# A bias sent through the second feed-forward matrix: partial sums on VectorE instead of eight products on TensorE

**Profiler page.** The page is one execution under the profiler, slowest core; times in us unless marked ns, Lnnn a source line. Parts: engine busy times, 40 slices in busy tenths (PEclk is TensorE's granted clock), DMA queues, the critical chain, the costliest instruction groups (busy, mean ns, idle before and its releaser), DMA issues.

```text
span 77.9 us, 1106 instructions; the slowest of 8 cores (77.0 to 77.9 us)
## 1 busy us (share of the span) xinstructions
PE 72.0 (92%) x376; PEld 57.3 (74%) x376; DVE 54.5 (70%) x115; ACT 41.0 (53%) x62; POOL 40.5 (52%) x58
## 2 busy tenths in 40 slices
PE   4999999999999999999999999999999999999600
PEld 4963444443787699989698888888889999999500
DVE  0000069999889979999889999998778096666540
ACT  6000002344499999996929598999274004433320
POOL 3000007899999905214453197560099998544420
PEclk9999999999999999999999999999999999999999
DMA  0799999999930079690000000000009991017211
GB/s 2 251 287 266 366 269 279 300 307 217 311 147 0 0 111 158 104 171 3 4 0 0 0 0 0 8 4 0 0 10 171 166 172 23 8 61 272 71 67 67
DMA packets 4854, 9.07 MB, mean 116 GB/s; under 512 B 368, under 2 KB 3184, under 8 KB 4848
## 3 DMA queue, kind: packets, MB, share of 16 engines
q1 hardware_dynamic: 2736, 6.90, 29.0%
q0 software_dynamic: 2112, 2.10, 18.7%
HBM read 5.85 MB, written 1.05 MB: 89 GB/s over the span
## 4 chain that ended last, share of the span: by engine, by line
PE 69%; POOL 11%; issue 7%; DVE 7%; ACT 2%; POOLq 1%; DVEq 0%
PE ps L241 65%; POOL k_tok L726 6%; POOL qk_pre L716 4%; DVE qk_max L546 3%; DVE qk_pre L541 2%; PE ps L321 2%; PE ps L291 2%; ACT q_t L466 1%; POOLq L35 1%; POOL rstd L772 1%; DVE stats L657 1%; DVE xs L655 1%; DVE xs L665 1%; ACT m L461 0%; POOL shift L777 0%
## 5 line engine op out<-in xcount | busy, mean ns | idle before, releaser
L716 POOL TENSOR_TENSOR qk_pre<-qk_pre,qk_max 128x512 f32<-128x512 f32 x8 | 9.4, 1182 | 11.3 <-DVE qk_max L546 11.3
L241 PE MATMUL ps<-w2q,h_hi 128*128 128x256 f32 x64 | 14.6, 276 | 0.0
L241 PE MATMUL ps<-w2q,h_lo 128*128 128x256 f32 x64 | 14.6, 276 | 0.0
L426 ACT ACTIVATE qk_exp<-qk_pre 128x512 f32<-128x512 f32 x8 | 5.1, 632 | 15.9 <-POOL qk_pre L716 15.7
L541 DVE TENSOR_TENSOR qk_pre<-ps,bqk_rows 128x512 f32<-128x512 f32 x8 | 5.5, 683 | 10.5 <-PE ps L241 10.4
L749 POOL TENSOR_TENSOR h_lo<-qk_pre,h_hi 128x512 fp32r<-128x512 f32 x8 | 11.2, 1811 | 1.9 <-ACT qk_pre L489 1.9
L241 PEld LDWEIGHTS ps<-w2q,h_hi 128*128 128x128 f32 x64 | 12.0, 188 | 0.0
L241 PEld LDWEIGHTS ps<-w2q,h_lo 128*128 128x128 f32 x64 | 12.0, 188 | 0.0
L494 ACT ACTIVATE xs<-xs,shift,rstd 128x256 f32<-128x256 f32 x7 | 4.2, 604 | 11.0 <-POOL shift L777 11.0
L241 PE MATMUL ps<-x_hi,w1q 128*128 128x512 f32 x32 | 9.9, 400 | 0.0
L241 PE MATMUL ps<-x_lo,w1q 128*128 128x512 f32 x32 | 9.6, 391 | 0.0
(11 more groups left out here) (76 smaller groups left out, 131.6 us busy)
## 6 DMA issues: line engine op xcount, KB each, us to landing
w<-w_t SPq DMA_DIRECT2D x4, 512.0 KB, 12.5
xs<-bo_b_rows POOLq DMA_DIRECT2D x4, 512.0 KB, 5.7
xs<-x SPq DMA_DIRECT2D x2, 512.0 KB, 11.9
lead_sb<-lead_second SPq DMA_DIRECT2D x1, 512.0 KB, 5.8
xt_second<-x_second SPq DMA_DIRECT2D x1, 512.0 KB, 7.2
wvo<-wvo_t SPq DMA_DIRECT2D x1, 512.0 KB, 13.1
out<-xs SPq DMA_DIRECT2D x1, 512.0 KB, 2.7
out<-xs SPq DMA_DIRECT2D x4, 128.0 KB, 1.8
```

What stands on the lines that cost most here:

```text
L241: return nc.tensor.matmul(dst, lhs, rhs, start=start, stop=stop)
L426: nc.scalar.activation(qk_exp[b][:, j, :], qk_pre[:, j, :], ACT.Exp).then_inc(exp_done, 1)
L716: nc.gpsimd.tensor_tensor(heads(qk_pre[:, j, :]), heads(qk_pre[:, j, :]), qk_max[:, j, :].unsqueeze(2).to_broadcast([P, 2 * HEADS, HD]), A ...
```

**Starting point.**

- time, median of 3 runs: 79.78 us (79.73 to 89.68)
- profiled execution: its time: 79.69 us
- its span, slowest core (all cores 77.0 to 77.9): 77.9 us
- TensorE busy: 72.0 us, 92%
- VectorE busy: 54.5 us, 70%
- ScalarE busy: 41.0 us, 53%
- GpSimd busy: 40.5 us, 52%

**Reference program.**

```python
def block(x):                                    # x: 16 x 512 x 256, f32
    q_kern, k_kern = exp(q - max(q)), exp(k - max(k))      # per head, 16 heads of 16
    y = q_kern @ (k_kern^T v) / (q_kern . sum(k_kern) + 1e-6)
    x = layernorm(x + y @ Wo.T + bo)             # x1
    h = relu(x @ quant(W1).T + b1)               # quant: -1, 0 or 1; h: 1024 wide
    return layernorm(x + h @ quant(W2).T + b2)
```

**Modification.** VectorE multiplies each odd chunk of W2 (128 rows of 256) by its column of b1 and sums the four in `b1w2`, one operation behind each odd chunk of the second batch. TensorE sums `b1w2` over the partitions with one product by ones, after the first output tile, into the upper half of bank 7. The b2 row is then added to x1 by eight GpSimd operations, behind all of its chunk work, instead of by two accumulating transfers. The second batch's output tiles use the banks of the first layer.

```diff
-        b1_hi = sb("b1_hi", [P, NF // 2, P], F32R)
-        b1_lo = sb("b1_lo", [P, NF // 2, P], F32R)
+        b1w2 = sb("b1w2", [P, D])
...
-        F2 = (0, 1, 6, 7)
-        B1W2 = 0
+        F2 = [(0, 1, 6, 7), F1]
+        B1W2 = 7
...
             def b1_through_w2():
-                pe.wait_ge(b1_set, 3)
-                pe.wait_ge(w_quant, 4)
-                pe.wait_ge(x1lo_ready, ND)
-                for i in range(NF // 2):
-                    for part in (b1_hi, b1_lo):
-                        last = mm(ps[:, B1W2, 0:D], part[:, i, :], w2q[:, 2 * i + 1, :],
-                                  i == 0 and part is b1_hi, i == NF // 2 - 1 and part is b1_lo)
-                last.then_inc(b1w2_done, 1)
+                pe.wait_ge(b1w2_part, NF // 2)
+                pe.wait_ge(x1lo_ready, ND * NB)
+                mm(ps[:, B1W2, D:2 * D], ones[:, :], b1w2[:, :], True, True).then_inc(b1w2_done, 1)
 
             def ffn2(b, j):
                 if b == 0:
-                    if j == 0:
+                    pe.wait_ge(x1lo_ready, ND * NB)
+                    if F2[b][j] == B1W2:
                         pe.wait_ge(b2_ready, 1)
-                    pe.wait_ge(x1lo_ready, ND * NB)
                 else:
-                    pe.wait_ge(r2_done, j + 1)
+                    f = NF - NH + j
+                    pe.wait_ge(hlo_ready[1] if unbiased(f) else h_ready, chunks_before(1, f) + 1)
...
             for f in range(2, NF):
-                if f == NF // 2:
-                    b1_through_w2()
                 ffn1(1, (f,))
             for b in range(NB):
                 for j in range(NJ):
                     ffn2(b, j)
+                    if (b, j) == (0, 0):
+                        b1_through_w2()
...
+            def b1_times_w2(f):
+                dve.wait_ge(w_quant, 4)
+                i = f // 2
+                w = w2q[:, f, :].bitcast(F32)
+                if i == 0:
+                    nc.vector.tensor_scalar(b1w2[:, :], w, b1_col[:, f:f + 1], None, ALU.mult).then_inc(b1w2_part, 1)
+                else:
+                    dve.wait_ge(b1w2_part, i)
+                    nc.vector.scalar_tensor_tensor(b1w2[:, :], w, b1_col[:, f:f + 1], b1w2[:, :], ALU.mult,
+                                                   ALU.add).then_inc(b1w2_part, 1)
...
             def residual2(b, j):
                 n = NJ * b + j
-                dve.wait_ge(s_x1b2[b], 16)
+                dve.wait_ge(x1_biased, n + 1)
...
             for f in range(1, NF, 2):
                 h_parts(1, f)
-                if f == NF // 2 - 1:
-                    b2_row()
+                b1_times_w2(f)
+            b2_row()
...
-            def x1_plus_b2(b):
+            def x1_plus_b2(b, j):
                 pool.wait_ge(b2_ready, 1)
                 pool.wait_ge(x1t_done, ND * b + ND)
-                nc.gpsimd.dma_start(xs[b][:, :, :], on_all_tiles(bo_b2_rows[:, 1, :]), accum_op=ALU.add).then_inc(s_x1b2[b], 16)
+                nc.gpsimd.tensor_tensor(xs[b][:, j, :], xs[b][:, j, :], bo_b2_rows[:, 1, :], ALU.add).then_inc(x1_biased, 1)
...
-            b1_high()
             rstd_1(0, 0)
             rstd_1(0, 1)
-            b1_low()
             rstd_1(1, 0)
             rstd_1(1, 1)
             for f in range(0, NF, 2):
                 h_low(0, f)
-            x1_plus_b2(0)
-            x1_plus_b2(1)
             for f in range(0, NF, 2):
                 h_low(1, f)
+            for b in range(NB):
+                for j in range(NJ):
+                    x1_plus_b2(b, j)
             for b in range(NB):
                 for j in range(NJ):
                     rstd_2(b, j)
```

More of the change, by code:

```diff
@@ L124, in attention_ffn_block @@
         s_xbo = [sem(f"s_xbo{b}") for b in range(NB)]
-        s_x1b2 = [sem(f"s_x1b2{b}") for b in range(NB)]
+        x1_biased = sem("x1_biased")
         s_out = sem("s_out")
@@ L170, in attention_ffn_block @@
         b1_set = sem("b1_set")
+        b1w2_part = sem("b1w2_part")
         b1w2_done = sem("b1w2_done")
@@ L368, in ffn2 @@
                     for part in (h_hi, h_lo):
-                        last = mm(ps[:, F2[j], 0:D], part[b][:, f, j * P:(j + 1) * P], w2q[:, f, :],
+                        last = mm(ps[:, F2[b][j], 0:D], part[b][:, f, j * P:(j + 1) * P], w2q[:, f, :],
                                   f == 0 and part is h_hi, f == NF - 1 and part is h_lo)
@@ L648, in b2_row @@
                 dve.wait_ge(b1w2_done, 1)
-                nc.vector.tensor_tensor(bo_b2_rows[:, 1, :], ps[:, B1W2, 0:D], bo_b2_rows[:, 1, :], ALU.add).then_inc(b2_ready, 1)
+                nc.vector.tensor_tensor(bo_b2_rows[:, 1, :], ps[:, B1W2, D:2 * D], bo_b2_rows[:, 1, :], ALU.add).then_inc(b2_ready, 1)
             def residual2(b, j):
                 n = NJ * b + j
-                dve.wait_ge(s_x1b2[b], 16)
+                dve.wait_ge(x1_biased, n + 1)
                 dve.wait_ge(f2_done, n + 1)
-                nc.vector.tensor_tensor(xs[b][:, j, :], ps[:, F2[j], 0:D], xs[b][:, j, :], ALU.add).then_inc(r2_done, 1)
+                nc.vector.tensor_tensor(xs[b][:, j, :], ps[:, F2[b][j], 0:D], xs[b][:, j, :], ALU.add).then_inc(r2_done, 1)
                 dve.wait_ge(r2_done, n + 1)
@@ L754, in b1_negative @@
                 nc.gpsimd.tensor_scalar(b1_neg[:, :], b1_col, -1.0, None, ALU.mult).then_inc(b1_set, 1)
[L756 to L768, removed]
             def rstd_2(b, j):
```

**Predicted.** TensorE was taken to bound the kernel from 45.8 us to its last product. Its terms, -0.95 for removed products, +0.45 for the product by ones and +0.35 of wait, gave -0.15 us: 79.65 us, range 79.0 to 80.4.

**After the run.** The kernel now needs 0.67% more time.

The kernel became slightly slower: the ratio of after to before, over 23 runs of each, is 1.0067, 95% interval 1.005 to 1.0084, so +0.53 us (0.40 to 0.67) on 79.79 us. Within 2% it is "the same", and it lies inside the forecast range of 79.0 to 80.4 us, but it moved the other way than forecast, which was -0.15 us. (The plain median after is 88.77 us, because more of its runs fell into a state where one die is granted a lower TensorE clock; all ratios here leave such runs out, and the undisturbed ones after lie between 79.86 and 80.53 us.)

A forecast was written before the change was run, and what follows sets the result against it.

The forecast's parts named there:

- The eight products go, 0.95 us.: On TensorE ahead of the second layer: the eight products of b1 with W2 are removed, saving 0.95 us.
- The product by ones costs 0.45 us.: On TensorE: one added product of 128x256 f32 with ones, two overlapping records, 0.45 us for both.
- VectorE's added operations take 0.42 us each, the last one ends near 59.8 us, and TensorE waits 0.3 to 0.4 us.: Behind each odd chunk VectorE adds 0.42 us, just level with TensorE, which waits after the first output tile from 59.5.
- GpSimd's additions and the later stores stay off the path.: GpSimd's eight additions at 0.73 us end near 66.9, backlog gone by seventh tile; first store near 71.2, before the last.
- The strongest way to slower: VectorE stretches GpSimd's additions to 1.2 us, backlog reaches the last tile, kernel takes 82 us; slower by over 2%: 0.06.

**Why the prediction was wrong.**

The main cause of the measured outcome: TensorE, which bounds this stage, stands 0.78 us waiting for VectorE's last partial sum ahead of the product by ones. The change took 0.95 us of products off TensorE and put 0.78 us of wait and 0.55 us of product in their place, +0.38 us of the measured +0.53 (0.40 to 0.67). With that product moved behind the second output tile, where VectorE has long finished, the wait was gone and the ratio to the kernel before fell from 1.0058 to 0.9983 on the same chip, 0.6 us.

Point by point:

- "The eight products go, 0.95 us." Right: they took 0.95 to 0.96 us on every core, and from the first product of the first layer to the first of the second pass 16.70 to 16.80 us before and 15.74 after.
- "The product by ones costs 0.45 us." Right where TensorE does not wait ahead of it (0.43 to 0.45 us on all cores). Behind the wait, in the changed kernel, it costs 0.55 us. These 0.1 us are the smaller part of the miss.
- "VectorE's added operations take 0.42 us each, the last one ends near 59.8 us, and TensorE waits 0.3 to 0.4 us." This step failed, by size. The mechanism, VectorE just level with TensorE and a wait at the product, was right. But three of the operations took 0.48 us, and the first took 0.84: 0.76 us until the next operation starts, where an operation of 0.42 us would leave 0.34. VectorE had no idle time from there to the end of the chain, so its last chunk started 0.36 us later than forecast (58.26 instead of 57.9) and its last operation added 0.06 more. That makes a wait of 0.78 us where 0.35 were forecast, and with the 0.1 us of the product it turned -0.15 into +0.38.
- Where the 0.42 us came from: the addition of the b2 row in the kernel before, which reads one input from PSUM and ran while GpSimd stood idle. Neither holds for the added operations. The change itself put GpSimd to work beside the first of them: before, GpSimd waited 4.09 us there for the b2 row, and its chunk work came later.
- Why the first took 0.84 us: it ran beside a GpSimd operation. That one ran from 53.21 to 54.50; the VectorE operation started 0.62 us behind its start and ended at 54.67, 0.17 us behind its end. Put ahead of chunk 1, where GpSimd was idle or just ending, the same operation took 0.34 to 0.35 us in two runs on two chips, and at full clock TensorE's gap fell from 1.32 to 0.98 us. The trace before already held the case. Two operations of this form and size took 0.73 us together with GpSimd idle (it had ended at 38.87 and started again at 39.72), and 1.17 us beside a GpSimd operation:

```profile
38.91 0.73 DVE L625 TENSOR_SCALAR xs<-xs,mv,rstd 128x256 f32<-128x256 f32 x2 [0.27 <-POOL rstd L744]
...
45.24 1.30 POOL L749 TENSOR_TENSOR h_lo<-qk_pre,h_hi 128x512 fp32r<-128x512 f32 x1
45.85 1.17 DVE L625 TENSOR_SCALAR xs<-xs,mv,rstd 128x256 f32<-128x256 f32 x2
```

- The Trainium skill has this in "SBUF — State Buffer", section "Who interferes with whom": VectorE's tensor_scalar in a two-port mode and a GpSimd operation share one pair of ports, and the second to start waits until the first has finished. The trace agrees, with the end at 54.67 tied to GpSimd's and not to a doubled duration. The same section of the Trainium skill has a VectorE operation with two SBUF inputs contend with a GpSimd operation that reads SBUF: with the first sum put early, the second took 0.56 instead of 0.48 us, and it had started 0.27 us ahead of a GpSimd operation's end.
- "GpSimd's additions and the later stores stay off the path." Right as the main point: the additions took 5.6 us and their backlog was gone by the seventh tile, and in the kernel before, on the chip with the lower clock, issuing the first batch's store 4.3 us late changed nothing (ratio 1.0004, interval 0.9976 to 1.0032).
- The strongest way to slower, VectorE stretching GpSimd's additions to 1.2 us each, did not occur: they took 0.7 us. The contention came the other way round, GpSimd holding up VectorE.

The time stayed inside the forecast range of 79.0 to 80.4 us only because every term is small beside that range; the balance of the terms, which decides the sign, was wrong.

What stays open: 0.15 us of the +0.53, about the distance from the middle of the interval to its end. On two of eight cores in the one profile the end came 0.45 us later behind the last operation; whether that belongs to the change or to that execution was not settled, and the same kernel profiled on another chip did not show it (2.64 to 2.71 us on all cores). Taking the first partial sum out from beside GpSimd gave 0.34 us on TensorE but no gain in time that could be seen (ratio 1.0064 against 1.0058, 7 runs).

**What to carry to other kernels.**

When work moves from the bounding engine to a neighbour, compare the neighbour's pace per step, with the added work, to the bounding engine's, and look where its result is asked for: level pace means that every misjudged tenth arrives as a wait, and asking one step later takes the wait away. Look then at the slack of whoever needs the result: here the later result cost 0.2 us at the end of the kernel, against 0.8 us won on TensorE. For an added f32 tensor_scalar between SBUF tensors on VectorE, look at what GpSimd does at that moment, and at what it will do after the change, and take the duration from a row of the same form where it was busy.

**What the runs showed of the hardware.**

The sign of this change depends on the granted TensorE clock. At full clock TensorE makes two chunks in 1.83 us, VectorE needs 1.84, and the change cost 0.67% on one chip and 0.58% on another. On a chip whose clock was granted at 0.81 in the mean of that stretch, two chunks take 2.10 us, VectorE idles, and a kernel with the same TensorE and VectorE program took 0.9948 of the time before (0.9923 to 0.9972); the change exactly as made was not run there. The three chips that served this study took 79.8, 82.1 and 89.9 us for the same kernel before.

A tensor_scalar of 128x256 f32 from SBUF to SBUF took 0.34 to 0.35 us on VectorE with GpSimd idle, and 0.84 us when it started 0.62 us into a GpSimd operation of 1.3 us.
